# Cross-attention and expert kernel: VectorE's reciprocal of the softmax sums placed behind the quantisation chain

**Trace summary.** The page is one execution under the profiler, slowest core; times in us unless marked ns, Lnnn a source line. Parts: engine busy times, 40 slices in busy tenths (PEclk is TensorE's granted clock), DMA queues, the critical chain, the costliest instruction groups (busy, mean ns, idle before and its releaser), DMA issues.

```text
span 762.5 us, 14723 instructions
## 1 busy us (share of the span) xinstructions
PE 654.0 (86%) x4208; PEld 581.2 (76%) x4208; DVE 616.8 (81%) x1548; ACT 493.3 (65%) x1959; POOL 315.1 (41%) x339
## 2 busy tenths in 40 slices
PE   3681605479999999999999999999987999999998
PEld 2361404368888888888888888888876999999997
DVE  4899898548988998989889889888887666667764
ACT  2535327267788778787878787888873555555553
POOL 1577455435645545546456455455455000000000
PEclk9786755679999999999999999999999999999999
DMA  9152033200000000000000000000019700000000
GB/s 286 32 194 83 28 109 112 76 7 2 8 15 9 8 21 0 7 21 7 7 14 7 14 7 7 21 0 8 15 37 357 183 9 8 7 7 7 7 8 8
DMA packets 25060, 33.54 MB, mean 44 GB/s; under 512 B 1872, under 2 KB 19904, under 8 KB 24768
## 3 DMA queue, kind: packets, MB, share of 16 engines
q1 hardware_dynamic: 20048, 23.37, 9.6%
q0 software_dynamic: 4976, 9.75, 5.5%
HBM read 25.10 MB, written 3.15 MB: 37 GB/s over the span
## 4 chain that ended last, share of the span: by engine, by line
PE 67%; DVE 22%; issue 5%; POOL 3%; DMA 1%; ACT 1%; SPq 1%; DVEq 0%; ACTq 0%
PE bank L742 12%; PE bank L683 7%; PE bank L762 7%; PE bank L672 7%; PE bank L624 6%; PE bank L636 6%; PE bank L657 6%; PE bank L650 5%; PE bank L640 3%; PE bank L751 3%; PE bank L664 3%; DVE ym L1288 2%; POOL small L327 2%; DVE yb L1280 1%; DVE small L1080 1%
## 5 line engine op out<-in xcount | busy, mean ns | idle before, releaser
L327 POOL TENSOR_TENSOR small<-small,nhalf 128x2 f32<-128x2 f32 (+3 forms) x159 | 129.0, 822 | 265.2 <-DVE small L1362 133.7
L436 POOL TENSOR_TENSOR prob<-prob,small 128x512 f32<-128x512 f32 x64 | 67.9, 1061 | 96.4 <-DVE small L1274 96.4
L954 ACT ACTIVATE prob<-bank,small 128x128 f32<-128x128 f32 x256 | 90.6, 371 | 8.5 <-DVE small L1269 8.1
L742 PE MATMUL bank<-w,mTh 128*128 128x352 f32 x288 | 93.0, 324 | 0.0
L742 PE MATMUL bank<-w,mTl 128*128 128x352 f32 x288 | 92.6, 323 | 0.0
L945 ACT ACTIVATE qkT<-bank,small 128x512 f32<-128x512 f32 x64 | 49.9, 780 | 46.5 <-PE bank L650 46.3
L1401 DVE SCALAR_TENSOR_TENSOR hh<-sil,dw,bank 128x176 f32<-128x176 f32 x144 | 50.7, 394 | 35.0 <-ACT sil L1008 29.9
L930 ACT ACTIVATE qn<-bank 128x128 f32<-128x128 f32 x256 | 67.2, 287 | 9.9 <-PE bank L624 9.9
L683 PE MATMUL bank<-wp_hi,zq 128*128 128x256 f32 x256 | 69.5, 305 | 3.8 <-DVE zq L1292 1.9
L650 PEld LDWEIGHTS bank<-ident,qn 128*128 128x128 f32 x384 | 41.8, 142 | 37.4 <-DVE qn L1260 32.1
L657 PE MATMUL bank<-qkT 128*128 128x128 f32 x512 | 67.6, 275 | 1.3 <-ACT qkT L947 1.3
(11 more groups left out here) (184 smaller groups left out, 1908.9 us busy)
## 6 DMA issues: line engine op xcount, KB each, us to landing
w<-w13T POOLq DMA_DIRECT2D x6, 1056.0 KB, 8.7
stage<-w_all SPq DMA_DIRECT2D x12, 512.0 KB, 3.9
stage<-wprojT SPq DMA_DIRECT2D x8, 512.0 KB, 3.4
w2s<-w2T POOLq DMA_DIRECT2D x6, 384.0 KB, 8.2
wkvx<-w_kvxT SPq DMA_DIRECT2D x1, 2048.0 KB, 8.7
x_tok<-x SPq DMA_DIRECT2D x1, 1024.0 KB, 5.8
ctx_all<-ctxT SPq DMA_DIRECT2D x1, 1024.0 KB, 8.0
out<-x_tok SPq DMA_DIRECT2D x2, 512.0 KB, 3.1
```

The lines of the kernel that those rows point to most:

```text
L327: pool.tensor_tensor(dst, src, nhalf[:, 0:n], ALU.pow).then_inc(done, 1)
L742: mm = pe.matmul(o[(p + par) % 2][:, 0:PW], xs[:, par, k], w13[:, k, ab, p], start=(i == 0), stop=(i == 2 * KB - 1))
L954: mm = copy(prob[:, h], pS[:, h * P:(h + 1) * P], ACT.Exp, bias=nmx[:, s % 2, h:h + 1], accum_out=rsum[:, s % 2, h:h + 1])
```

**Timings so far.**

| | before |
|---|---|
| median of 3 runs | 762.36 us |
| the profiled execution's own time | 764.41 us |
| its span | 762.5 us |
| TensorE matmul busy | 654.0 us (86%) |
| VectorE busy | 616.8 us (81%) |
| ScalarE busy | 493.3 us (65%) |
| GpSimd busy | 315.1 us (41%) |
| from 163 to 570 us: TensorE busy / granted clock | 392.27 of 407.00 us / 1.00 |
| from 163 to 570 us: VectorE busy | 362.06 of 407.00 us |

**Reference program.**

```python
ln_out = _ln(hidden_states, ln_w, ln_b)
q = _ln(_fp8_linear_pertensor(ln_out, wq, ...).reshape(b, s, g, hpg, d), ...)   # likewise k, qx
core = _gqa(q, k, v)                  # softmax(q k^T * scale) v, 16 heads in 8 groups
xout = _gqa(qx, kx, vx)               # the same against the condition
cat = jnp.concatenate([core, xout], axis=-1)
catq = _div_clamp_fp8(cat, proj_smooth)         # divide, clamp, bfloat16, fp8 grid
return jnp.einsum('bsi,oi->bso', catq, wproj) * (proj_in_scale * proj_w_scale)
```

**Patch.** In VectorE's slot the call that finishes the quantisation of group n-2 moves ahead of the call that inverts the softmax sums of group n-1. Nothing else differs.

```diff
                 if earlier(2):
                     start_quantise(n - 2, (s - 2) % UN)
+                    finish_quantise(n - 2, (s - 2) % UN)
                 if earlier(1):
                     invert_sum(n - 1, (s - 1) % UN)
-                if earlier(2):
-                    finish_quantise(n - 2, (s - 2) % UN)
                 if s == 2 and not first:
                     add_proj(b - 1)
```

**Forecast.** The prediction took TensorE to pace the 64 attention slots, with the late reciprocal closing a loop of about 7.4 us a slot. It summed 762 + 58 (loop) + 20 (powers) to about 840 us, range 808 to 868.

**After the run.** The edit cost 4.7% of the run time.

| | before | after |
|---|---|---|
| median of 4 runs each | 763.4 us | 799.17 us |
| lowest and highest | 760.12 to 765.28 us | 796.22 to 800.96 us |
| the profiled execution's own time / span | 764.41 / 762.5 us | 796.22 / 794.3 us |
| TensorE matmul busy | 654.0 us (86%) | 655.9 us (83%) |
| VectorE busy | 616.8 us (81%) | 610.7 us (77%) |

The change makes the kernel slower: ratio 1.047, 95% interval 1.0419 to 1.052, about 36 us. The prediction was 840 us (808 to 868): the way was right, the size was about twice too large. The attention block took the whole difference, at a full TensorE clock (granted 1.00) before and after. From the first to the last of the 64 starts of L1280, VectorE's first operation of the quantisation, the timeline has 412.2 us before (6.54 us a slot) and 448.9 us after (7.13).

The account below looks back on a forecast made before the run.

Parts of the forecast that it names:

- TensorE as the pace: 64 attention slots: TensorE, busy 392 of 407 us, paces them; one slot in about 6.5 us.
- The margin: TensorE's transpose of the probabilities: 1.6 us after the divide's end, against a delay of about 2.85 us, so it waits.
- The length of the loop: Plain slot, transpose through quantisation chain, reciprocal and divide: about 7.4 us against 6.5, costing 58 us in 64 slots.
- The path over the powers: Divide ahead of GpSimd's next power, delaying VectorE's normalisation: leads in half the slots, 0.3 us a slot, some 20 us.
- The way to the other side: TensorE's margin swallows the delay; projection gets its input 0.15 us earlier per slot; near 753 us; chance of faster 0.02.

**Why the prediction had the direction and missed the size.**

The main cause of the slowdown: the reciprocal starts 2.2 us later in the slot, GpSimd's divide of the probabilities hangs on it, and two loops close through the divide. One returns over TensorE's transpose of the probabilities and the values product, the other over GpSimd's powers for the next slot and VectorE's normalisation. With the transpose freed from the divide alone the kernel took 788.05 us, with the powers taken from behind it alone 775.42 us, with both 751.63 us, against 799.17 us as changed and 763.4 us before. The parts do not add up, because the longer loop leads in each slot. Nor can the 36 us be shared out exactly: computing the powers early also takes away a wait that the kernel before already had (15.8 us in 290 us), and why 751.63 us lies below the kernel before was not taken apart.

- **TensorE as the pace.** The prediction took TensorE, busy for 392 of 407 us, to pace the slots. It does not set the 6.54 us by itself: with the same TensorE instructions and both loops open the mean slot was 6.32 us.
- **The margin.** The prediction set TensorE's margin, 1.6 us from the divide's end to the transpose, against a delay of about 2.85 us and concluded that the transpose would wait. It does: it came about 1.65 us after the divide's end on average before and comes 0.06 us after it now. The delay itself is 2.17 us, for the reason that follows.
- **The length of the loop: here it failed.** The prediction took the quantisation chain to end "about 3.5 us after the start of L1280", VectorE's first operation of it, and so a plain slot, one without work of the input normalisation behind the divide, of 7.4 us. That length is that of the kernel before less the reciprocal. In it the bitwise-and of the chain (L1288) takes 1.01 us, because the divide runs beside it. Move the reciprocal behind the chain and the divide leaves too: the bitwise-and takes 0.29 us, the chain ends after 2.85 us, and the plain slot is 2.77 (to the reciprocal) + 0.25 (to the divide) + 1.04 (the divide) + 0.06 (to the transpose) + 2.51 (to the next L1280) = 6.63 us. In 64 slots 0.72 us make 46 us by which the sum was too large. It was also shown the other way round: with a GpSimd instruction of the divide's size put back beside the bitwise-and, in the order of the kernel after, that operation took 1.01 us again, the plain slots took the 7.4 us that were forecast, and the kernel took 849.83 us.
- **The path over the powers.** The prediction called it hidden in plain slots and leading where the input normalisation adds work, in half of the slots, at 0.3 us a slot on average. It is hidden in the plain slots: with the transpose freed from the divide they took 6.21 and 6.30 us, against 6.63 with both loops closed. But not half, six of the eight slots of a tile carry such work behind the divide, and these six take 6.79 to 8.00 us. The two in which GpSimd has 1.2 us of it are followed by the longest waits for powers, up to 1.5 us. Since the mean slot is 7.13 us where the plain one is 6.63, the rest is 0.5 us and not 0.3, so this term was too small by about 13 us and hid a part of the first error. With both terms as measured, 0.09 us a slot for the plain loop (6.63 against the mean 6.54 before) and 0.5 for the powers, 64 slots add 38 us, or about 801 us, against 799.17 measured.
- **The way to the other side**, that TensorE's margin swallows the delay: it does where the delay is smaller, but without the gain. With the reciprocal only behind the bitwise-and, the transpose still had about 0.9 us to spare, and the kernel took 768.44 us, 5 us more than before.

The Trainium skill's page "SBUF — State Buffer", section "Who interferes with whom", says that VectorE and GpSimd share one pair of ports under an exclusive lock: a `tensor_scalar` in a two-port mode shuts out a GpSimd operation or is shut out by it, and so does a `tensor_tensor` with both inputs in SBUF against a GpSimd operation that reads SBUF, as the divide does; whichever starts first keeps the ports for its whole instruction. The trace agrees on who is slowed. The bitwise-and issued 0.20 us after the divide took 1.01 us; beside no GpSimd operation it took 0.29. With the reciprocal behind the addition, the two-input subtraction started 0.16 us ahead of the divide, and the divide took 1.40 us and not 1.04. It does not agree to the full length: had each begun its work only at the other's recorded end, they would have taken 1.15 and 1.54 us, 0.14 us more in both cases. No row here shows the mode of the bitwise-and. The slowing did not vanish with the change, it moved: the small additions to the variances, now beside the divide, rose from 162 to 512 ns on average, but the powers that need them stand behind the divide anyhow and start at most 0.10 us later than GpSimd could.

**What to carry to other kernels.**

An operation that is put off takes its followers with it, on every engine: follow each one back to the place where the operation was put off, since any of them can close a loop, and the longest sets the slot. The duration of a row is that of its neighbourhood: where VectorE and GpSimd overlap, look at what ran beside the row before using it in a sum for another order. An operation that takes 1.01 us on 128x512 16-bit values while its like in the same chain take 0.3 us is such a sign.

**What the runs showed of the hardware that was not expected.**

- A GpSimd multiplication of 128x512 beside it lengthened a VectorE `tensor_scalar` of 0.29 us to 1.01 us, in all 45 instances of a stretch of the kernel before.
- The blocked operation ended 0.15 us after the divide's recorded end (388.78 against 388.63) and 0.16 us after that of the added instruction (409.45 against 409.29), though it takes 0.29 us alone; recorded ends on GpSimd are rough.
- In these runs the side that started second paid: in one order VectorE lost 0.72 us per slot, in another GpSimd lost 0.36 us.
- The smallness of an operation did not protect it: two VectorE `tensor_scalar` on 128x4 and 128x2 values took 1.11 us together beside the divide, and 0.25 us without it.
